# Edge loops of a graph kernel: one semaphore per batch of records and per pair of rows, and no run-time checks on tile numbers

### What is the reference?

```python
# layer 1: graph attention, 8 heads
e = leaky_relu(el[src] + er[dst], 0.2)
e = exp(e - segment_max(e, dst)[dst])
a = e / segment_sum(e, dst)[dst]
out = segment_sum(feat[src] * a[:, :, None], dst)
# layer 2: attention over slices of the nodes
# layer 3: messages, then a GRU
h = concatenate([x[row], x[col]], axis=-1)          # row = src, col = dst
msgs = silu(h @ W1.T + b1) @ W2.T + b2
agg = segment_sum(msgs, row) / (cnt + 1e-08)
# layer 4: 8 experts, the best 2 of each node
```

### What was edited?

It is the same in both loops. The 32 semaphores of records become 8, one per batch, each raised by 4 loads; the 32 semaphores of rows become 16, one per pair of tiles, each raised by 2 gathers. GpSimd waits and increments `started` once per batch in place of once per tile. The reads of starts and of tile numbers, on SyncE, VectorE and TensorE, are made without the check that the value lies between its bounds.

```diff
-        rec_landed = [sem(f"rec_landed{s}") for s in range(SLOTS)]
-        row_landed = [sem(f"row_landed{s}") for s in range(SLOTS)]
+        rec_landed = [sem(f"rec_landed{c}") for c in range(BSETS)]
+        row_landed = [sem(f"row_landed{n}") for n in range(SLOTS // 2)]
...
                         _, start = nc.values_load_multi_w_load_instructions(
-                            k.start_dst[0:1, bass.ds(g * SLOTS + part * 8, 8)], engines=(SP,), min_val=0, max_val=EP)
+                            k.start_dst[0:1, bass.ds(g * SLOTS + part * 8, 8)], engines=(SP,), min_val=0, max_val=EP,
+                            skip_runtime_bounds_check_because="the table of starts is cut to them where it is made")
...
-                            sp.dma_start(rec[:, s, :], t["rec_gat"][bass.ds(start[n], P), :]).then_inc(rec_landed[s], 16)
+                            sp.dma_start(rec[:, s, :], t["rec_gat"][bass.ds(start[n], P), :]).then_inc(rec_landed[s // BATCH], 16)
...
                     for s in range(SLOTS):
-                        pool.wait_ge(rec_landed[s], 16 * (g + 1))
-                        pool.sem_inc(started, 1)
+                        if s % BATCH == 0:
+                            pool.wait_ge(rec_landed[s // BATCH], 16 * BATCH * (g + 1))
+                            pool.sem_inc(started, 1)
                         nc.gpsimd.indirect_dma_start(
                             rows[:, s, :], None, t["gat_rows"][:, :],
-                            bass.IndirectOffsetOnAxis(ap=rec[:, s, 0:1], axis=0)).then_inc(row_landed[s], 16)
+                            bass.IndirectOffsetOnAxis(ap=rec[:, s, 0:1], axis=0)).then_inc(row_landed[s // 2], 16)
...
-                    for s in range(s0, s0 + BATCH):
-                        dve.wait_ge(rec_landed[s], 16 * (g + 1))
+                    dve.wait_ge(rec_landed[c], 16 * BATCH * (g + 1))
...
-                    dve.wait_ge(row_landed[s], 16 * (g + 1))
-                    dve.wait_ge(row_landed[s + 1], 16 * (g + 1))
+                    dve.wait_ge(row_landed[s // 2], 32 * (g + 1))
...
                     return nc.values_load_multi_w_load_instructions(
-                        k.tile_dst[0:1, bass.ds(q, BATCH)], engines=(DVE,), min_val=0, max_val=NT - 1)[1]
+                        k.tile_dst[0:1, bass.ds(q, BATCH)], engines=(DVE,), min_val=0, max_val=NT - 1,
+                        skip_runtime_bounds_check_because="the table of tiles is cut to them where it is made")[1]
...
                     return nc.values_load_multi_w_load_instructions(
-                        k.tile_dst[0:1, bass.ds(q, BATCH)], engines=(PE,), min_val=0, max_val=NT - 1)[1]
+                        k.tile_dst[0:1, bass.ds(q, BATCH)], engines=(PE,), min_val=0, max_val=NT - 1,
+                        skip_runtime_bounds_check_because="the table of tiles is cut to them where it is made")[1]
```

More of the change, by code:

```diff
@@ L1607, in _ @@
                         _, start = nc.values_load_multi_w_load_instructions(
-                            k.start_src[0:1, bass.ds(g * SLOTS + part * 8, 8)], engines=(SP,), min_val=0, max_val=EP)
+                            k.start_src[0:1, bass.ds(g * SLOTS + part * 8, 8)], engines=(SP,), min_val=0, max_val=EP,
+                            skip_runtime_bounds_check_because="the table of starts is cut to them where it is made")
                         for n in range(8):
@@ L1612, in _ @@
                             sp.wait_ge(raised, g * BSETS + s // BATCH + 1)
-                            sp.dma_start(rec[:, s, :], t["rec_src"][bass.ds(start[n], P), :]).then_inc(rec_landed[s], 16)
+                            sp.dma_start(rec[:, s, :], t["rec_src"][bass.ds(start[n], P), :]).then_inc(rec_landed[s // BATCH], 16)
             @block.gpsimd
@@ L1658, in add_rows @@
                         s0 = c * BATCH + 2 * h
-                        for s in (s0, s0 + 1):
-                            dve.wait_ge(row_landed[s], 16 * (g + 1))
+                        dve.wait_ge(row_landed[s0 // 2], 32 * (g + 1))
                         last = nc.vector.tensor_tensor(
@@ L1675, in tiles @@
                     return nc.values_load_multi_w_load_instructions(
-                        k.tile_src[0:1, bass.ds(q, BATCH)], engines=(DVE,), min_val=0, max_val=NT - 1)[1]
+                        k.tile_src[0:1, bass.ds(q, BATCH)], engines=(DVE,), min_val=0, max_val=NT - 1,
+                        skip_runtime_bounds_check_because="the table of tiles is cut to them where it is made")[1]
                 def body(g, first, last):
@@ L1767, in tiles @@
                     return nc.values_load_multi_w_load_instructions(
-                        k.tile_src[0:1, bass.ds(q, BATCH)], engines=(PE,), min_val=0, max_val=NT - 1)[1]
+                        k.tile_src[0:1, bass.ds(q, BATCH)], engines=(PE,), min_val=0, max_val=NT - 1,
+                        skip_runtime_bounds_check_because="the table of tiles is cut to them where it is made")[1]
                 def body(g, first, last):
```

### What does the profiler show before the change?

How to read it: one execution, slowest core, us unless ns; L and a number is a source line. 1 busy time by engine, 2 the same in 40 slices (tenths; PEclk the granted TensorE clock), 3 DMA queues, 4 the chain that set the end, 5 groups by cost and what they waited for, 6 DMA issues and landing times. The chain is left out here.

```text
span 2450.8 us, 49575 instructions
## 1 busy us (share of the span) xinstructions
PE 1815.8 (74%) x10625; PEld 1373.1 (56%) x10626; DVE 1696.8 (69%) x3955; ACT 561.4 (23%) x988; POOL 1453.6 (59%) x1498
## 2 busy tenths in 40 slices
PE   3938820588888888267787989888885998258993
PEld 2418720455555556234563767666663676258993
DVE  6988890577777777856455767676766566776674
ACT  1200000111111111033201333333332222116661
POOL 0057777577777777677744777777773110307881
PEclk8969965688888887589898999999998999569997
DMA  3103201344444444200002444444434000332225
GB/s 106 39 13 107 76 1 60 72 110 110 110 110 110 110 109 101 50 1 1 1 17 67 106 107 107 106 106 107 106 105 76 1 0 0 102 110 80 84 85 186
DMA packets 218751, 187.11 MB, mean 76 GB/s; under 512 B 152955, under 2 KB 182909, under 8 KB 218368
## 3 DMA queue, kind: packets, MB, share of 16 engines
q0 software_dynamic: 58624, 126.32, 18.8%
q1 hardware_dynamic: 156858, 56.29, 9.3%
q10 hardware_dynamic: 3142, 3.20, 0.4%
HBM read 159.96 MB, written 25.70 MB: 76 GB/s over the span
## 5 line engine op out<-in xcount | busy, mean ns | idle before, releaser
L177 POOL DMA_INDIRECT tab_rec_src<-p_pair,p_place x392 | 428.2, 1092 | 137.8 <-issue 114.8
L910 POOL DMA_INDIRECT p_rows<-tab_gat_rows,p_rec x416 | 410.1, 986 | 141.7 <-issue 124.3
L1621 POOL DMA_INDIRECT p_rows<-tab_msg_rows,p_rec x416 | 397.7, 956 | 154.9 <-issue 125.5
L1086 PE MATMUL banks<-p_msg,p_hot 128*128 128x264 f32 x832 | 312.4, 522 | 6.7 <-DVE large L977 6.6
L1672 DVE TENSOR_TENSOR large<-large,banks 128x257 f32 x416 | 174.4, 419 | 144.7 <-issue 83.1
L1753 PE MATMUL banks<-large,p_hot_t 128*128 x832 | 212.2, 400 | 64.6 <-DVE p_msg L1661 37.0
L1086 PEld LDWEIGHTS banks<-p_msg,p_hot 128*128 128x128 f32 x832 | 179.2, 245 | 94.4 <-DVE large L977 61.1
L1763 PE MATMUL banks<-p_msg,p_hot 128*128 128x257 f32 x832 | 209.0, 388 | 16.8 <-DVE large L1672 16.8
L1753 PEld LDWEIGHTS banks<-large,p_hot_t 128*128 128x128 f32 x832 | 153.1, 194 | 122.0 <-issue 104.9
L977 DVE TENSOR_TENSOR large<-large,banks 128x264 f32 x416 | 178.0, 428 | 32.5 <-issue 5.3
L1028 ACT COPY p_hot_t<-banks 128x512 f32<-128x512 f32 x104 | 60.9, 585 | 510.6 <-PE banks L1065 343.6
(11 more groups left out here) (476 smaller groups left out, 3799.5 us busy)
## 6 DMA issues: line engine op xcount, KB each, us to landing
p_low<-tab_low_rows SPq DMA_DIRECT2D x14, 896.0 KB
p_rec<-tab_rec_gat SPq DMA_DIRECT2D x416, 9.0 KB
p_rows<-tab_gat_rows,p_rec POOLq DMA_INDIRECT x416, 2.8
p_rec<-tab_rec_src SPq DMA_DIRECT2D x416, 1.0 KB
p_rows<-tab_msg_rows,p_rec POOLq DMA_INDIRECT x416, 2.7
tab_rec_src<-p_pair,p_place POOLq DMA_INDIRECT x392
p_w_l<-in_e_w SPq DMA_DIRECT2D x8, 512.0 KB, 6.0
p_w<-in_e_w SPq DMA_DIRECT2D x8, 512.0 KB
```

Of the source, the lines that this page charges most:

```text
L177: nc.gpsimd.indirect_dma_start(table[0:EP, :], bass.IndirectOffsetOnAxis(ap=place[:, s, j:j + 1], axis=0), pair[:, s, j, :], None).then_in ...
L910: nc.gpsimd.indirect_dma_start(rows[:, s, :], None, t["gat_rows"][:, :], bass.IndirectOffsetOnAxis(ap=rec[:, s, 0:1], axis=0)).then_inc(ro ...
L1086: nc.tensor.matmul(k.ps[:, 4 + n, 0:W], hot[:, c * BATCH + n, :], msg[:, c, n, :], start=True, stop=True).then_inc(multiplied, 1)
L1621: nc.gpsimd.indirect_dma_start(rows[:, s, :], None, t["msg_rows"][:, :], bass.IndirectOffsetOnAxis(ap=rec[:, s, 0:1], axis=0)).then_inc(ro ...
```

### What were the times without the change?

| | |
|---|---|
| time, median of 3 | 2453.64 us (2453.56 to 2457.21) |
| profiled execution: its time, and its span | 2452.53 us, 2450.8 us |
| busy: TensorE | 1815.8 us, 74% |
| busy: VectorE | 1696.8 us, 69% |
| busy: GpSimd | 1453.6 us, 59% |
| busy: ScalarE | 561.4 us, 23% |

### Faster or slower?

The kernel now needs 1.2% more time.

The changed kernel takes 2484.51 us (median; 2482.03 to 2486.11), beside 2455.43 us for the kernel before on the same chip: a ratio of 1.0117, 95% interval 1.0099 to 1.0134. It is slower by 29 us.

The account below looks back on a forecast made before the run. The prediction took GpSimd's indirect gathers to pace both edge loops, at an unchanged 1.25 us or so each. Only loop starts (loss) and ends (gain) moved, summing to about -2 us: 2451 us, range 2432 to 2459.

Parts of the forecast that it names:

- no change as the likeliest case: Whole kernel: time within 0.2% of the kernel before, chance 0.49, against 0.33 for faster and 0.18 for slower.
- What paces the loop: Both edge loops: GpSimd's gathers set the pace; in the first, 410.1 us busy plus 124.3 us idle on issue.
- The semaphore work on GpSimd costs nothing: GpSimd, both loops: waits and increments seem hidden behind the running gather; if not, dropping three of four gives 31 us.
- The pace of about 1.25 us stays: GpSimd's gathers: one still comes about every 1.25 us, though three of four waits and increments go.
- VectorE's gain: VectorE behind the tile numbers: idle of about 0.74 us per batch gets shorter, but mostly turns into waiting for rows.
- The side named as the strongest danger: GpSimd at batch borders: the four-record wait recurs after each batch, giving about 2460 us; slower by over 0.2%: chance 0.18.
- The ends: Each loop: first gather 3 to 4 us later, partly given back; at the end some 3 to 5 us gained.

### Why was the prediction wrong?

The prediction was 2451 us, no change as the likeliest case, in a range from 2432 to 2459 us; measured were 2484.51 us.

**The main cause.** The change makes GpSimd's gathers longer. A gather that starts while VectorE runs an instruction with two inputs in SBUF stands still until this ends, and ends 0.82 us after it, whereas a free gather takes 0.946 us in all. I call this the clash. The run-time checks had a part in where in the 5 us of a batch VectorE's product of rows and attention weights falls. Without them the starts of 122 gathers in place of 93 fall under the product, and more of its 0.68 us is left then: the loss under it is 41.4 us in place of 14.0 us. In all, the gathers of the attention loop lose 52.8 us in place of 17.0 us, and since GpSimd paces the loop, the loop grows by 35.7 us. Gains of 3.6 us elsewhere leave 32.1 us between the two profiled executions; between the medians it is 29.1 us. Taking out the checks alone gave 1.0098 of the time before and nearly the same busy time of the gathers (446.7 us, 410.1 before, 445.9 with the full change). With both large instructions of VectorE in that loop, the product and the comparison that makes the one-hot matrices, replaced by copies with one input in SBUF, no gather was over 1000 ns, and the changed kernel took 2435.86 us.

The Trainium skill states this rule on the page "SBUF — State Buffer", section "Who interferes with whom": a VectorE instruction with two SBUF inputs contends with a GpSimd instruction that reads SBUF. The gather here reads its 128 row numbers from SBUF (`rec[:, s, 0:1]`), and this case's trace agrees: under VectorE's sums, which have one input in PSUM, none of 100 gathers was long in the kernel before, and under the product, with two inputs in SBUF, 61 of 93.

**What paces the loop: right.** GpSimd's gathers, with 410.1 us busy and 124.3 us of issue in a stretch of 535.7 us. The loop grew by 35.7 us as their busy time grew by 35.8 us.

**The semaphore work on GpSimd costs nothing: right.** The idle time on issue was 126.1 us with one wait and increment per gather and 126.1 us with one per four. The shared semaphores alone, with all checks kept, gave 1.0024 of the time before (1.0008 to 1.0040), as the gathers lose 5.3 us more to the same clash; why these semaphores shift VectorE against the gathers is open.

**"The pace of about 1.25 us stays": the step that failed.** I took the gathers' length as given, put its change at nothing, and let VectorE's gain turn into harmless waiting. The waiting came (109.7 us for rows, before 5.3), but the mean gather went from 986 to 1072 ns, and with the idle time on issue the pace from 1.28 to 1.37 us. The 1.25 us were already the pace of the undisturbed gather: 534 us over 416 gathers are 1.28 us. The profile before had the sign: a mean of 986 over a median of 946, and a maximum of 1450 ns. Those 40 ns times 416 are about 17 us that something took from the engine that sets the pace, and whatever takes them can take more when another engine's rhythm changes.

**The side named as the strongest danger: did not occur.** I put about 2460 us on the case that GpSimd's wait for four records recurs at every batch of four tiles. It waited for records once, for 0.3 us, between 450 and 950 us of the changed kernel.

**The ends: small, and partly mis-sized.** At the start of a loop the first gather now waits for four records in place of one. I gave this a loss of 3 to 4 us, part of it given back by the reads without checks. The first gather of the attention loop came at 447.2 us, 1.2 us sooner than before (448.4); with the checks taken out but one semaphore per tile kept, it came at 445.6 us. So in these single executions the wait costs 1.6 us and the reads without checks give back 2.8 us. At the end, where VectorE trails the gathers less, I gave a gain of 3 to 5 us per loop. The last sum of the attention loop came 13.2 us after the last gather (1031.8 less 1018.6), before 14.8 (998.9 less 984.1), a gain of 1.6 us; in the message loop it was 1.9 us (13.6 for 15.5).

**What the change is worth without the clash.** With the product and the one-hot comparison replaced by copies with one input in SBUF, the kernel before took 2450.17 us and the changed one 2435.86 us: the removed checks and shared semaphores then save 14.3 us. Between the profiled executions 9.0 us come from VectorE, which trails the gathers less (its last sum starts 14.0 in place of 23.0 us after the last gather). With the clash the same change costs 29.1 us, about twice what it saves without. Both edited kernels leave out part of the computation (the attention weights and the comparison), so the 14.3 us tell what the clash hides; no kernel that does the whole work was measured without it.

**What stays open.** With the check put back on VectorE's tile numbers in the attention loop alone the changed kernel took 2467.14 us, and its gathers lost 36.7 us, 16.1 us less: about half of the way. Which of the other checks, on TensorE and SyncE, gives the rest was not tried. What sets the phase is thus only known in part; that the loss lies in gathers held up by VectorE's instructions with two SBUF inputs is shown.

### What carries over to other kernels?

When an engine that paces a loop shows a mean length above its median, find which instruction of another engine runs as the long ones start, before anything is changed on that other engine: a gain there shifts the phase and can cost more than it saves. Where GpSimd gathers set the pace, let VectorE's large instructions have at most one input in SBUF, or keep them clear of the gathers' starts. Here a change that sped up the engine that follows cost 29.1 us while the clash was there, and saved 14.3 us once it was out.

### What did the hardware show that I had not expected?

- The inputs decide, and not the length: under an instruction with one input in SBUF of the same length (680 ns) a gather takes its 0.95 us, under one with two it ends 0.82 us after that one's end.
- To hold a gather, VectorE's product needs a lead of about 0.045 us. In all traces 33 products began 0.003 to 0.044 us before a gather, and there the gather kept its 0.95 us and the product was the one that got longer, up to 0.767 in place of 0.68 us. All 460 gathers that started 0.045 us or more into a product, with at least 0.15 us of it left, took longer than 0.96 us.
- In the message loop of the changed kernel VectorE waits for rows even longer than in the attention loop (126.1 beside 109.7 us), and yet the gathers stay at a mean of 953 ns: its sum of rows reads PSUM for one input, and 93 gathers that started under it were all short. The clash is there too, but small: its one-hot comparison has two inputs in SBUF, lasts 0.42 us, and made 17 gathers longer than 1000 ns.
